# A decoder layer with two attentions and an experts' FFN on eight cores: centred columns ahead of the output rows, and the FFN's input without the norm's factor

### What is the reference?

```python
# x: (8, 112, 256); context: (8, 375, 256); 8 experts, TOP_K 2, hidden 352
x = _layernorm(x + linear_attention(x))                 # two key/value sets, SiLU features
x = _layernorm(x + cross_attention(x, context, mask))   # softmax, 16 heads, then out @ wo.T + bo
x = _layernorm(x + moe(x))

def moe(x):
    scores = sigmoid(x @ gate_w.T)
    _, sel = top_k(scores + expert_bias, 2)
    # routed: each chosen expert gets score * x; h = relu(. @ w_up.T)**2; out = h @ w_down.T, in bf16
    # shared: relu(x @ shared_w_up.T)**2 @ shared_w_down.T, in f32
    return routed + shared
# _layernorm(x) = (x - mean) / sqrt(var + 1e-5)
```

### What does the change do?

In PE's list the residual's two products leave the place ahead of the last weighting unit and go behind `columns_of(0)` and `rows_of(1)`; `second_output(0)` goes behind `columns_of(1)`, `centred_columns(1)` ahead of `second_output(1)`; three products of zeros go. On DVE the columns' addition goes ahead of the statistics. The FFN then works on `zc`, the centred rows without the norm's factor: the gate's weights are halved beforehand so that tanh takes the factor itself, the residual becomes `zc` times the standard deviation, the shared down products and the experts' are summed in one bank, and the last norm's epsilon is scaled by the square of the second norm's variance term. On ACT one shared hidden tile goes ahead of tanh, and `turned(0)` ahead of `weighted(2)`.

```diff
@@ gpsimd
+            pool.wait_ge(l_small, 16)
+            nc.gpsimd.tensor_scalar(gate_half[:, :], sm[:, S_GW:S_GW + CT * E], 0.5, None, ALU.mult).then_inc(
+                c_gate, 1)
             rstd(2)
-            pool.wait_ge(n_rs[2], 1)
-            nc.gpsimd.tensor_scalar(rs_half[:, :], rstds[2][:, :], 0.5, None, ALU.mult).then_inc(g_half, 1)
-            nc.gpsimd.tensor_tensor(rs_square[:, :], rstds[2][:, :], rstds[2][:, :], ALU.mult).then_inc(g_square, 1)
-            pool.wait_ge(x2_ready, 1)
+            pool.wait_ge(c_half, 1)
+            nc.gpsimd.tensor_tensor(std[:, :], var_eps[2][:, :], half_col[0:S, :], ALU.pow).then_inc(g_std, 1)
+            nc.gpsimd.tensor_tensor(var_square[:, :], var_eps[2][:, :], var_eps[2][:, :], ALU.mult).then_inc(g_square, 1)
+            pool.wait_ge(zc_ready, 1)
             pool.wait_ge(g_route, 7)
             for e in XS[2]:
-                nc.gpsimd.tensor_scalar(xs[:, e, :], x2[:, :], ssel[:, e:e + 1], None, ALU.mult).then_inc(e_xs[2], 1)
+                nc.gpsimd.tensor_scalar(xs[:, e, :], zc[:, :], ssel[:, e:e + 1], None, ALU.mult).then_inc(e_xs[2], 1)
@@ scalar
-            act.wait_ge(g_mm, 1)
-            act.wait_ge(g_half, 1)
-            nc.scalar.activation(gt[:, :], bank[7][0:S, 0:E], ACT.Tanh, scale=rs_half[:, 0:1]).then_inc(g_tanh, 1)
...
-            for ht in range(HT):
+            shared_relu(0)
+            shared_square(0)
+            act.wait_ge(g_mm, 1)
+            act.wait_ge(n_rs[2], 1)
+            nc.scalar.activation(gt[:, :], bank[7][0:S, 0:E], ACT.Tanh, scale=rstds[2][:, 0:1]).then_inc(g_tanh, 1)
+            for ht in range(1, HT):
                 shared_relu(ht)
                 shared_square(ht)
-            act.wait_ge(x2_ready, 1)
+            act.wait_ge(zc_ready, 1)
+            act.wait_ge(g_std, 1)
+            nc.scalar.activation(residual[:, :], zc[:, :], ACT.Copy, scale=std[:, 0:1]).then_inc(residual_ready, 1)
             act.wait_ge(g_route, 7)
...
+            turned(0)
             weighted(2)
-            turned(0)
             turned(2)
@@ vector
-            dve.wait_ge(z2_mm, 1)
-            statistics(2, sum_bank[0:S, 0:C])
             dve.wait_ge(zcT_mm, 1)
             nc.vector.tensor_tensor(zcT[:, :, :], tiled(turned_bank[:, 0:CT * S], CT), x1b[:, :, :],
                                     ALU.add).then_inc(zcT_ready, 1)
-            normalise(2, x2[:, :], sum_bank[0:S, 0:C], x2_ready)
+            dve.wait_ge(z2_mm, 1)
+            statistics(2, sum_bank[0:S, 0:C])
+            nc.vector.tensor_scalar(zc[:, :], sum_bank[0:S, 0:C], mean_var[2][:, 0:1], None,
+                                    ALU.subtract).then_inc(zc_ready, 1)
...
-            dve.wait_ge(s_down, 1)
-            dve.wait_ge(g_square, 1)
-            nc.vector.scalar_tensor_tensor(out=xsh[:, :], in0=bank[1][0:S, 0:C], scalar=rs_square[:, 0:1], in1=x2[:, :],
-                                           op0=ALU.mult, op1=ALU.add).then_inc(s_out, 1)
...
-            statistics(3, bank[5][0:S, 0:C])
+            variance(3, bank[5][0:S, 0:C])
+            dve.wait_ge(g_square, 1)
+            nc.vector.scalar_tensor_tensor(out=var_eps[3][:, :], in0=var_square[:, :], scalar=EPS,
+                                           in1=mean_var[3][:, 1:2], op0=ALU.mult, op1=ALU.add).then_inc(n_stat[3], 1)
@@ tensor
             for u in range(1, UNITS - 1):
                 weigh(u)
+            rows_of(0)
+            weigh(UNITS - 1)
...
-            add_tokens(sum_bank[0:S, 0:C], x1b, start=True)
-            rows_of(0)
-            weigh(UNITS - 1)
+            def residual_rows(t):
+                nc.tensor.matmul(sum_bank[0:S, t * P:(t + 1) * P], x1b[:, t, :], ident, start=t == 0, stop=False)
             columns_of(0)
+            residual_rows(0)
             rows_of(1)
-            second_output(0)
+            residual_rows(1)
             centred_columns(0)
             columns_of(1)
-            keep_warm(1, bank[6])
+            second_output(0)
+            centred_columns(1).then_inc(zcT_mm, 1)
             second_output(1).then_inc(z2_mm, 1)
-            centred_columns(1).then_inc(zcT_mm, 1)
-            keep_warm(2, bank[6])
+            pe.wait_ge(c_gate, 1)
             pe.wait_ge(zcT_ready, 1)
-            product(bank[7][0:S, 0:E], lambda t: zcT[:, t, :],
-                    lambda t: sm[:, S_GW + t * E:S_GW + (t + 1) * E]).then_inc(g_mm, 1)
+            product(bank[7][0:S, 0:E], lambda t: zcT[:, t, :], lambda t: gate_half[:, t * E:(t + 1) * E]).then_inc(
+                g_mm, 1)
...
-                return nc.tensor.matmul(bank[1][0:S, 0:C], hs2[0:n, ht, :], sd[0:n, ht, :], start=ht == 0,
-                                        stop=ht == HT - 1)
-            for ht in range(HT - 1):
+                return nc.tensor.matmul(bank[5][0:S, 0:C], hs2[0:n, ht, :], sd[0:n, ht, :], start=ht == 0,
+                                        stop=False)
+            for ht in range(HT):
                 shared_down(ht)
...
             turn(0)
+            pe.wait_ge(residual_ready, 1)
+            nc.tensor.matmul(bank[5][0:S, 0:C], ident[0:S, 0:S], residual[:, :], start=False, stop=False)
             turn(1)
-            shared_down(HT - 1).then_inc(s_down, 1)
+            up(0)
             turn(2)
             turn(3)
-            up(0)
             up(1)
             turn(4)
             turn(5)
             up(2)
-            pe.wait_ge(s_out, 1)
-            nc.tensor.matmul(bank[5][0:S, 0:C], ident[0:S, 0:S], xsh[:, :], start=True, stop=False)
             down(0)
```

More of the change, by code:

```diff
@@ L103, in program @@
         neg_half = sb("neg_half", [P, 1])
+        half_col = sb("half_col", [P, 1])
         one_col = sb("one_col", [P, 1])
@@ L147, in program @@
         zcT = sb("zcT", [P, CT, S])
[L148 to L152, removed]
+        gate_half = sb("gate_half", [P, CT * E])
+        zc = sb("zc", [S, C])
+        std = sb("std", [S, 1])
+        residual = sb("residual", [S, C])
+        var_square = sb("var_square", [S, 1])
         gt = sb("gt", [S, E])
@@ L200, in program @@
         n_stat, n_rs = sems("n_stat", 4), sems("n_rs", 4)
-        z1_ready, x1_ready, x2_ready, y_ready = sem("z1_ready"), sem("x1_ready"), sem("x2_ready"), sem("y_ready")
+        z1_ready, x1_ready, zc_ready, y_ready = sem("z1_ready"), sem("x1_ready"), sem("zc_ready"), sem("y_ready")
         k_mm, k_out, v_mm, v_out = sems("k_mm", CT), sems("k_out", CT), sems("v_mm", KT), sems("v_out", KT)
@@ L207, in program @@
             sem("b_oT"), sem("b_otr"), sem("b_rec"), sem("b_ob"), sem("b_obTmm"), sem("b_obT"), sem("z2_mm"))
-        zcT_mm, zcT_ready, g_half = sem("zcT_mm"), sem("zcT_ready"), sem("g_half")
+        zcT_mm, zcT_ready = sem("zcT_mm"), sem("zcT_ready")
+        c_half, c_gate, g_std, residual_ready = sem("c_half"), sem("c_gate"), sem("g_std"), sem("residual_ready")
         c_b2mean, c_b2c, c_o2mean, c_o2c = sem("c_b2mean"), sem("c_b2c"), sem("c_o2mean"), sem("c_o2c")
-        g_square, g_mm, g_tanh, g_route, s_mm, s_relu, s_sq, s_down, s_out = (
-            sem("g_square"), sem("g_mm"), sem("g_tanh"), sem("g_route"), sem("s_mm"), sem("s_relu"), sem("s_sq"),
-            sem("s_down"), sem("s_out"))
+        g_square, g_mm, g_tanh, g_route, s_mm, s_relu, s_sq = (
+            sem("g_square"), sem("g_mm"), sem("g_tanh"), sem("g_route"), sem("s_mm"), sem("s_relu"), sem("s_sq"))
         e_xs, e_turn, e_xsT = sems("e_xs", 3), sem("e_turn"), sems("e_xsT", 2)
@@ L267, in _ @@
             nc.gpsimd.memset(neg_half[:, :], -0.5).then_inc(c_ones, 1)
+            nc.gpsimd.memset(half_col[:, :], 0.5).then_inc(c_half, 1)
             nc.gpsimd.memset(mean_mat[:, :], 1.0 / C).then_inc(c_ones, 1)
@@ L419, in shared_square @@
                 nc.scalar.activation(hs2[:, ht, :], hsr[:, ht, :], ACT.Square).then_inc(s_sq, 1)
-            for ht in range(HT):
+            shared_relu(0)
[4 more added lines that the diff above has]
+            for ht in range(1, HT):
                 shared_relu(ht)
                 shared_square(ht)
-            act.wait_ge(x2_ready, 1)
+            act.wait_ge(zc_ready, 1)
+            act.wait_ge(g_std, 1)
+            nc.scalar.activation(residual[:, :], zc[:, :], ACT.Copy, scale=std[:, 0:1]).then_inc(residual_ready, 1)
             act.wait_ge(g_route, 7)
             def weighted(e):
-                nc.scalar.activation(xs[:, e, :], x2[:, :], ACT.Copy, scale=ssel[:, e:e + 1]).then_inc(e_xs[1], 1)
+                nc.scalar.activation(xs[:, e, :], zc[:, :], ACT.Copy, scale=ssel[:, e:e + 1]).then_inc(e_xs[1], 1)
             def turned(e):
@@ L525, in _, with variance @@
                                         c_o1c, 1)
-            def statistics(m, src):
+            def variance(m, src):
                 nc.vector.bn_stats(stat[m][:, :], src).then_inc(n_stat[m], 1)
@@ L531, in statistics @@
                 dve.wait_ge(n_stat[m], 2)
+            def statistics(m, src):
+                variance(m, src)
```

(33 more changed lines are left out.)

### What did one profiled run look like?

One profiled execution on the slowest core, in us unless ns is written; L12 is line 12 of the kernel. 1 busy time (PEld: TensorE's weight loads), 2 busy tenths in 40 slices (PEclk: granted clock), 3 DMA queues, 4 the chain that ended last, 5 costly groups with the idle time before them and its releaser, 6 DMA issues.

```text
span 53.6 us, 1007 instructions; the slowest of 8 cores (52.9 to 53.6 us)
## 1 busy us (share of the span) xinstructions
PE 46.1 (86%) x374; PEld 32.7 (61%) x374; DVE 30.7 (57%) x86; ACT 23.4 (44%) x53; POOL 13.2 (25%) x30
## 2 busy tenths in 40 slices
PE   3999899994999999999999997998799899997000
PEld 1324788981699877676534385565498598994000
DVE  0039023689625936798188999430759976555420
ACT  4631025534380223161499992132029686880000
POOL 5729300070000093940000000000150990000400
PEclk9999999999999999999999999999999999999995
DMA  0696999999999951199999999989820000000002
GB/s 0 153 207 157 287 301 292 287 313 309 327 287 185 181 114 41 8 127 135 131 137 119 184 162 165 171 153 180 174 52 3 6 0 0 12 0 0 0 8 77
DMA packets 4743, 7.30 MB, mean 136 GB/s; under 512 B 309, under 2 KB 3106, under 8 KB 4610
## 3 DMA queue, kind: packets, MB, share of 16 engines
q0 software_dynamic: 2336, 2.88, 37.8%
q1 hardware_dynamic: 2402, 4.35, 28.5%
HBM read 10.00 MB, written 0.11 MB: 189 GB/s over the span
## 4 chain that ended last, share of the span: by engine, by line
PE 32%; DMA 18%; issue 14%; DVE 12%; POOL 7%; ACT 6%; SPq 5%; POOLq 1%; ACTq 0%; DVEq 0%
DMA wk<-in_w_k 18%; DVE pr L585 8%; PE bank L681 6%; POOL xs L310 5%; PE bank L743 5%; PE bank L801 5%; ACT ex L382 4%; PE bank L880 3%; PE bank L859 2%; PE bank L843 2%; PE bank L749 2%; PE bank L759 2%; PE bank L870 1%; PE bank L689 1%; POOLq L67 1%
## 5 line engine op out<-in xcount | busy, mean ns | idle before, releaser
L280 POOL TENSOR_TENSOR rstds<-var_eps,neg_half 112x1 f32<-112x1 f32 x4 | 2.3, 566 | 28.5 <-DVE var_eps L532 28.5
L585 DVE TENSOR_TENSOR pr<-ex,bound 125x448 f32<-125x448 f32 (+1 forms) x8 | 6.3, 854 | 1.6 <-ACT ex L382 1.6
L382 ACT ACTIVATE ex<-bank,shift_col 125x448 f32<-125x448 f32 (+1 forms) x8 | 5.9, 823 | 0.7 <-PE bank L843 0.7
L701 PE MATMUL bank<-zeros 128*128 128x512 bf16 x12 | 5.0, 547 | 0.9 <-POOL zeros L264 0.9
L843 PE MATMUL bank<-qz,kT 64*125 64x448 f32 x24 | 5.2, 559 | 0.0
L689 PEld LDWEIGHTS bank<-fst,x_b 128*112 128x112 f32 x24 | 3.3, 183 | 1.5 <-DMA fst<-in_first 0.8
L689 PE MATMUL bank<-fst,x_b 128*112 128x128 f32 x24 | 3.8, 287 | 0.2 <-DVE x_b L471 0.2
L437 ACT ACTIVATE hr<-bank 128x336 bf16<-128x336 f32 x8 | 3.4, 453 | 1.0 <-PE bank L681 0.9
L743 PE MATMUL bank<-cc,wk 128*128 128x376 f32 x8 | 2.9, 488 | 0.7 <-DMA wk<-in_w_k 0.7
L843 PEld LDWEIGHTS bank<-qz,kT 64*125 64x125 f32 x24 | 2.2, 183 | 2.1 <-issue 2.1
L859 PE MATMUL bank<-pr,va 125*32 125x112 f32 x96 | 3.2, 264 | 0.3 <-DVE pr L585 0.3
(11 more groups left out here) (134 smaller groups left out, 93.1 us busy)
## 6 DMA issues: line engine op xcount, KB each, us to landing
wu<-in_w_up POOLq DMA_DIRECT2D x1, 1056.0 KB, 12.7
wd<-in_w_down POOLq DMA_DIRECT2D x1, 1024.0 KB, 16.7
wk<-in_w_k SPq DMA_DIRECT2D x3, 256.0 KB, 5.0
wq<-in_w_q SPq DMA_DIRECT2D x2, 256.0 KB, 7.7
wv<-in_w_v SPq DMA_DIRECT2D x1, 512.0 KB, 7.0
wo<-in_w_o SPq DMA_DIRECT2D x2, 256.0 KB, 9.4
sd<-in_sh_down SPq DMA_DIRECT2D x1, 384.0 KB, 12.4
wdl<-in_w_down_last POOLq DMA_DIRECT2D x1, 384.0 KB, 18.6
```

What stands on the lines that cost most here:

```text
L382: nc.scalar.activation(ex[u][:, halves].rearrange("p n h s -> p n (h s)"), banks[0:KP, first_bank + halves.start:first_bank + halves.stop, ...
L585: nc.vector.tensor_tensor(pr[u][:, halves].rearrange("p n h s -> p (n h) s"), ex[u][:, halves].rearrange("p n h s -> p (n h) s"), limit, A ...
L701: nc.tensor.matmul(to[:, :], zeros[:, 0:1].broadcast_to([P, P]), zeros[:, 0:1].broadcast_to([P, 512]), start=True, stop=True)
```

### How long did it take before?

| | |
|---|---|
| Time, median of 2 runs | 55.32 us (55.17 to 55.46) |
| The profiled execution: its time, its span | 55.39 us, 53.6 us |
| Spans of the eight cores | 52.9 to 53.6 us |
| PE busy | 46.1 us, 86% of the span |
| DVE busy | 30.7 us, 57% |
| ACT busy | 23.4 us, 44% |
| POOL busy | 13.2 us, 25% |

### Did it help?

New time over old: 0.9925, so faster.

| | before | after |
|---|---|---|
| Time, median of all runs | 55.72 us (41 runs) | 55.20 us (42 runs) |
| Ratio to before | 1 | 0.9925 (95% interval 0.9902 to 0.9947) |
| The profiled execution: its time, its span | 55.39, 53.6 us | 54.88, 53.1 us |
| PE, DVE, ACT, POOL busy | 46.1, 30.7, 23.4, 13.2 us | 46.2, 30.5, 23.6, 13.9 us |

The kernel is 0.75% faster, some 0.4 us, where 1.15 us (2%) was forecast.

The account below looks back on a forecast made before the run. The prediction took one chain up to the routing, then a full PE (5.70 of 5.70 us), as the bound; 0.5 + 0.35 - 0.1 + 0.4 = 1.15 us, from 55.32 to about 54.2 us, range 53.7 to 54.9 us.

Parts of the forecast that it names:

- first term: At the last weighting unit: moving the residual's products (0.69 us on PE) behind it brings the chain forward about 0.5 us.
- second term: Around the norm, up to tanh: dropping the factor's halving on POOL gains 0.35 us, less a loss of 0.1 us.
- columns' precedence: Ahead of the statistics: columns' addition (0.38 us) first, rows one pair later; mostly hidden by PE's earlier start, loss 0.1 us.
- third term: Experts' full PE stretch: last shared down product and residual, about 0.35 us each, move into the routing wait; 0.4 us counted.
- ACT's new order: In the experts' part: ACT's changed order hands back 0.15 to 0.3 us of the gain from moving two PE products.
- slower case: Full PE stretch: without products of zeros the granted clock falls, costing 2.5 us, 56.7 us total; slower by over 2%: 0.03.

### Why was the prediction wrong: one of three gains arrived?

The forecast was 54.2 us, 1.15 us less than before, as the sum of 0.5 us for the residual's products, 0.25 us net around the norm and 0.4 us in the experts' part. The kernel became 0.75% faster (ratio 0.9925, interval 0.9902 to 0.9947); in the trace the stretch from the first product of the softmax attention's scores to the output's issue fell from 26.13 to 25.76 us, by 0.37 us.

**The main cause of what was gained** is the move of the residual's two products from ahead of the last attention unit into waits behind it. With that move alone in the kernel before, the stretch took 25.72 us, 0.41 us less, slightly more than the whole change brought. The rest of the change, on top of it, cost 0.04 us. The prediction's first term said 0.5 and measured 0.41: right in mechanism and near in size. The unit's copy did come 0.48 us earlier, and 0.07 went back because the first moved product held PE ahead of the next turn.

**The second term failed.** It held that leaving out the factor's halving on POOL gains 0.35 us, that PE's earlier start on the second half hides most of what the columns' precedence costs (a loss of 0.1), and that one shared tile fits ahead of tanh. The halving was worth what was said: from the start of the factor to the start of tanh took 0.99 us before, and 0.66 us with the tile taken away from ahead of tanh. The other two were mis-sized. Making the columns first delays the statistics by 0.52 us (12.38 us after the first score product, 11.86 with the old order on PE and DVE restored). By the trace of the changed kernel the columns' products ahead of the rows on PE account for all of it: the rows are there at 37.39 us and the statistics start at 37.42. The columns' addition, which now stands ahead on DVE, ends at that same moment (37.45), so not the 0.38 us of the addition but the pair of products was the cost; the two orders were not restored one by one. PE's earlier start returned only 0.28 of it (`obT` 0.69 us earlier than before, 0.41 with the residual's move alone). And the shared tile did not fit: its relu cannot start before PE has made it, at 38.70 us in the trace of after, so tanh started at 39.20 with the factor ready at 38.91, 0.20 us later than without the tile. Together: 0.33 - (0.52 - 0.28) - 0.20 = -0.11 us where +0.25 was counted. The lead at the routing was 0.32 us, less than the residual's move alone gave.

**A second path stands close behind the routing.** The prediction treated the routing as the only chain into the experts. In the changed kernel it did end last: PE sat idle 0.16 us ahead of the first expert's turn until the weighted input was there, and ACT's last shared square was over 0.90 us before that turn (15.37 and 16.27 us after the first score product). But the change had put all three shared down products ahead of this turn on PE, and the last of them waits for that square. Moving the shared tile behind tanh made the routing 0.17 us earlier and the last square 0.30 us later; the turn stayed at 16.25 and the stretch at 25.75 us. With the old order of rows and columns restored too, the routing was ready 0.40 us earlier than in the changed kernel and the last square 0.45 us later, and the stretch took 25.89 us. With, besides, only the last shared down product moved behind the third expert's up product, 25.89 became 25.52 us. So this path is not what the forecast lost its time to; it is what took the gain of an earlier routing away.

**The third term failed almost wholly**: 0.4 us was counted for taking the last shared down product and the residual's product out of the stretch in which PE was busy 5.70 of 5.70 us, and the lead grew by 0.05 us there. A full PE was taken for the bound, and one of the two products was not even in that stretch: the last shared down product stood at 42.28 us, and from 42.00 to 43.50 PE was busy 1.36 of 1.50 us; the full stretch began at 43.50. In the changed kernel the first down product waits for a chain through ACT: turn, copy, up product, relu, square. The first up product came 0.75 us earlier than before, but the first relu stood in ACT's list behind a copy whose input PE now made behind that very up product, so the square came only 0.29 us earlier and PE idled 0.34 us. Putting the residual's product back into that place changed nothing (25.75 us); putting the relu ahead of the copy brought 25.52 us, with the square 0.44 us earlier, so this order accounts for 0.24 of the 0.35 us that the term lacks. The prediction did allow 0.15 to 0.3 us for ACT's new order, but the order that cost the time is an old one: the copy stood ahead of the relu before too, but PE made its turn ahead of the up product, and the relu started 0.50 us behind the up product's start. In the changed kernel it started 0.96 us behind it, and 0.50 us again with the relu ahead of the copy. It was the new order on PE that made the copy a wait. The other 0.11 us stays open.

The three misses, 0.09 + (0.25 + 0.09) + (0.4 - 0.05) = 0.78 us, are the gap between 1.15 and 0.37 us, with the second term taken as the lead at the routing less the residual's share, 0.32 - 0.41 = -0.09.

The Trainium skill says of ScalarE, VectorE and GpSimdE that their queues are "strict FIFO" (PSUM — Partial Sum Buffer, section Engine vs sequencer instructions). The trace agrees: the relu of a finished product waited 0.49 us (42.54 to 43.03) behind a copy that was not ready. The Trainium skill also advises, when the matmul engine waits for others, to work on the engines that block it (Perfetto Trace Analysis, section Optimization Strategies); the swap on ACT, worth 0.24 us, is a case of it.

The slower case, a lower granted clock once the products of zeros are gone, did not come: the granted clock was 1.00 from 43.00 to 48.70 us in the changed kernel, and so it was in every stretch from 25.00 us on, so no run shows the 2.5 us that this case was priced at. The last norm kept its length, as forecast: 2.09 us from its statistics to the output's issue before, 2.10 after.

What stays open: the restored order, the late shared down product and the relu ahead of the copy were not put together in one kernel, and neither the last shared down product nor the products of zeros were put back alone.

### What carries over to other kernels?

A product that has nothing to do with the chain is worth moving when it stands ahead of the chain's next step in an engine's list and falls into a wait elsewhere; check both ends in the timeline, as one such move here gave 0.41 us and the rest of the change nothing. Before counting work taken off a full engine as time, follow the first consumer behind it through every engine's list: if it waits for a chain, the freed time turns into idle time. When one engine's list is reordered, reorder the lists of the engines that serve it in the same way, and look for the second path that ends close behind the first.

### What was not expected of the hardware?

From the first score product to the output's issue the eight cores agreed to 0.02 us, in every kernel, and also where spans differed by over 2 us (52.2 to 54.5 us in the kernel with the relu first); the differences between cores came from earlier. In that kernel one core waited 1.58 us for a part of `wk` to land; on another the first four products with `wk` took 1.91 us instead of 1.03, with a granted clock of 1.00 in the rows, and why stays open. So a stretch of the trace told kernels apart at 0.03 us where the timed ratio's interval in the experiments was 0.4 to 0.6% (0.2 to 0.3 us) to either side.
